# GpSimd's constants and the zeroing of the block states moved to the first microseconds, first statistics on half a batch row, and one gated product per PSUM bank in an adaLN block with a state-space mixer and routed experts

## The diff under test

- POOL's constants (`iota_b` to `lower`) move from behind `v_exponents(3)` to its first lines, ahead of its first wait.
- `rowsel` shrinks from 12 x 4 x 128 to 12 x 4; the product that uses it reads each of its columns 128 times (step 0).
- The zeroing of `SBk` leaves POOL. DVE does it in four instructions of 128 x 1024 behind its three first ones.
- `X[:, 0]` is loaded in two halves with a semaphore each. DVE's first statistics wait for the first half alone. The kernel factors (`coefficients`) and the wait for the first modulation rows go behind the statistics of the second half.
- ACT issues the loads of `lngc`, `lnbc` and `in_bias` later: one behind its three first exponentials, two behind the 16 exponentials of the kernel.
- The product with the gate is one instruction for each bank, not four.

```diff
-        rowsel = sb("rowsel", [3 * B, B, P], BF16)
+        rowsel = sb("rowsel", [3 * B, B], BF16)
...
-                sp.dma_start(X[:, 0], x[0].rearrange("(i p) d -> p i d", p=P)).then_inc(s_x0, 16)
+                for h in range(2):
+                    i = HT * h
+                    sp.dma_start(X[:, 0, i:i + HT],
+                                 x[0, i * P:(i + HT) * P].rearrange("(i p) d -> p i d", p=P)).then_inc(s_x0[h], 16)
...
+            count_up(iota_b[:], P, 0, 1, 0)
...
+            step.mark(g.memset(rowsel[:], 0.0))
+            for k in range(2):
+                step.mark(g.memset(seg[k][:], 1.0))
+            step.settle()
+            for n in range(3):
+                last = g.affine_select(out=rowsel[:], in_=rowsel[:], pattern=[[-1, B]],
+                                       compare_op=ALU.not_equal, fill=1.0, base=-B * n, channel_multiplier=1)
...
-            def zero_states(q):
-                n = QD // B
-                g.memset(SBk[:, n * q:n * q + n].rearrange("p g j m -> p (g j m)"), 0.0).then_inc(s_sbz, 1)
...
             rstd(1, 0, s_vh, s_rh, 2 * B - 1)
-            zero_states(0)
-            zero_states(1)
             pool.wait_ge(s_n, 6)
             rstd(1, 1, s_vh, s_rh, 2 * B)
             v_exponents(3)
-            zero_states(2)
-            zero_states(3)
...
+                act.dma_start(lngc[:], ln_g.rearrange("(d a) -> d a", a=1)).then_inc(s_lnw, 16)
...
             last.then_inc(s_ke, 1)
+            with nc.allow_non_contiguous_dma("small vectors"):
+                for dst, src in ((lnbc[:], ln_b.rearrange("(d a) -> d a", a=1)),
+                                 (in_bias[:], in_b.rearrange("(a e) -> a e", a=1))):
+                    act.dma_start(dst, src).then_inc(s_w1, 16)
...
             step.mark(v.memset(KP[:, P:2 * P], 0.0))
+            for q in range(B):
+                n = QD // B
+                v.memset(SBk[:, n * q:n * q + n].rearrange("p g j m -> p (g j m)"), 0.0).then_inc(s_sbz, 1)
...
+                if first:
+                    coefficients()
+                    dve.wait_ge(s_mod, B // 2)
...
-            dve.wait_ge(s_x0, 16)
+            dve.wait_ge(s_x0[0], 16)
             step.mark(row_stats(tiles(X, 0, 0), 0, 0))
             step.settle()
             row_means(0, 0).then_inc(s_vx, 1)
-            dve.wait_ge(s_mod, B // 2)
+            dve.wait_ge(s_x0[1], 16)
             modulate(0, 0, first=True)
...
-                for g4 in range(4):
-                    last = v.tensor_tensor(zk[:, g4], src[:, g4], zk[:, g4], ALU.mult)
-                last.then_inc(s_yz, 1)
+                v.tensor_tensor(zk, src, zk, ALU.mult).then_inc(s_yz, 1)
...
-                    m.matmul(proj_banks(q)[:, k, :].rearrange("p (a c) -> p a c", a=2)[:, :, 0:PJ], rowsel[:, b, :],
+                    m.matmul(proj_banks(q)[:, k, :].rearrange("p (a c) -> p a c", a=2)[:, :, 0:PJ],
+                             bc(rowsel[:, b:b + 1], [3 * B, P]),
```

More of the change, by code:

```diff
@@ L274, in adaln_program @@
         s_w1 = sem("in_vectors_loaded")
+        s_lnw = sem("norm_gain_loaded")
         s_w = sem("mixer_weights_loaded")
@@ L317, in adaln_program @@
         s_br = sem("bias_parts_in_rows")
-        s_x0 = sem("first_batch_row_loaded")
+        s_x0 = [sem(f"first_batch_row_loaded{h}") for h in range(2)]
         s_vx = sem("input_variances_ready")
@@ L498, in _ @@
             g.memset(ones3[:], 1.0).then_inc(s_one, 1)
+            count_up(iota_b[:], P, 0, 1, 0)
+            count_up(giota_b[:], MAX_TILES, 0, 1, 0)
+            count_up(tiota_b[:], NT, 0, 1, 0)
+            count_up(erev[:], E, E, -1, 0)
+            count_up(k128[:], IC, 0, P, 0)
+            count_up(giota[:], MAX_TILES, 0, 1, 0)
+            g.memset(one8[:], 1.0)
+            step.mark(g.memset(rowsel[:], 0.0))
[5 more added lines that the diff above has]
+                                       compare_op=ALU.not_equal, fill=1.0, base=-B * n, channel_multiplier=1)
+                if n < 2:
+                    step.mark(last)
+                    step.settle()
+            last.then_inc(s_sel, 1)
+            for k in range(2):
+                g.memset(seg[k][:, :, 0:1], 0.0)
+            g.affine_select(out=lower[:], in_=onesb[:], pattern=[[1, P]], compare_op=ALU.is_gt, fill=0.0,
+                            base=0, channel_multiplier=-1).then_inc(s_one, 1)
             pool.wait_ge(s_iota, 1)
@@ L656, in _ @@
             act.dma_start(inw, in_w.rearrange("(a p) d -> p a d", p=P)).then_inc(s_w0, 16)
[L657 to L661, removed]
             act.wait_ge(s_ssm, 32)
@@ L672, in _ @@
             last.then_inc(s_ke, 1)
+            with nc.allow_non_contiguous_dma("small vectors"):
+                for dst, src in ((lnbc[:], ln_b.rearrange("(d a) -> d a", a=1)),
+                                 (in_bias[:], in_b.rearrange("(a e) -> a e", a=1))):
+                    act.dma_start(dst, src).then_inc(s_w1, 16)
             a.activation(AQ[:], LAT[:], ACT.Exp, scale=float(P)).then_inc(s_aq, 1)
             act.wait_ge(s_iwt, 1)
-            act.wait_ge(s_w1, 48)
+            act.wait_ge(s_lnw, 16)
             a.copy(inwT[:], PS[:, 0, 0:2 * D]).then_inc(s_iwc, 1)
@@ L869, in _ @@
             v.tensor_tensor(scT[:], cT[:], ecT[:], ALU.mult).then_inc(s_silu, 1)
[L870 to L875, removed]
             def tiles(buf, b, h):
@@ L929, in modulate, with coefficients @@
                 step.mark(row_stats(dst, 1, h))
+            def coefficients():
+                dve.wait_ge(s_bcp, 32)
+                step.mark(v.tensor_scalar(CP[:], CP[:], DT[:, 0:1], None, ALU.mult))
+                step.settle()
+                step.mark(v.tensor_tensor(CB32[:, 0:NS], CP[:], BP[:], ALU.mult))
+                step.settle()
+                v.transpose(CBT[:], CB32[:]).then_inc(s_cb, 1)
             def three_parts(row, part_row, tmp):
@@ L1290, in _ @@
             pe.wait_ge(s_iwc, 1)
-            pe.wait_ge(s_w1, 48)
+            pe.wait_ge(s_w1, 32)
             m.matmul(PS[0:3, 4, 0:2 * D], bc(lnbc[:], [P, 3]), inwT[:], start=True, stop=False, skip_group_check=True)
@@ L1318, in in_products @@
                 last.then_inc(s_uz, 1)
-            pe.wait_ge(s_x0, 16)
+            pe.wait_ge(s_x0[0], 16)
             fill(1, X[:, 0, 0:HT].rearrange("p i d -> p (i d)"), 2)
```

## The computation

```python
mod = (silu(c) @ wmod).reshape(B, 6, 1, D)
sa, ca, ga, sb, cb, gb = (mod[:, k] for k in range(6))
h = layernorm(x) * (1 + ca) + sa

# mixer
hn = layernorm(h) * ln_g + ln_b
u, z = split(hn @ in_w.T + in_b)
k[l, d] = sum_n exp(l * log_A[d, n]) * C[d, n] * B[d, n] * dt[d]
y = causal_convolution(u, k) * silu(z)
x = x + ga * clip(y @ out_w.T + out_b + h, -10, 10)

# experts
h = layernorm(x) * (1 + cb) + sb
f = h @ W_proj + b_proj;  e = argmax(f @ W_gate)      # one expert for each token, 1024 places each
o = gelu(layernorm(f @ W1[e] + b1[e]) * ln1_g[e] + ln1_b[e]) @ W2[e] + b2[e]
x = x + gb * layernorm(o)
```

## Baseline

| | us |
|---|---|
| median of 3 runs (lowest, highest) | 300.12 (299.92, 300.75) |
| the profiled execution | 300.46 |
| its span, from the first to the last instruction | 297.6 |
| busy PE / DVE / ACT / POOL | 256.1 / 219.5 / 150.2 / 190.5 |

### One profiled run, no edit

How to read it: one execution, slowest core, us unless ns; L and a number is a source line. 1 busy time by engine, 2 the same in 40 slices (tenths; PEclk the granted TensorE clock), 3 DMA queues, 4 the chain that set the end, 5 groups by cost and what they waited for, 6 DMA issues and landing times.

```text
span 297.6 us, 6458 instructions
## 1 busy us (share of the span) xinstructions
PE 256.1 (86%) x1753; PEld 167.4 (56%) x1754; DVE 219.5 (74%) x895; ACT 150.2 (50%) x381; POOL 190.5 (64%) x229
## 2 busy tenths in 40 slices
PE   0998989798699999789679999999899989999730
PEld 0554655488686678564324666566556645665520
DVE  1799996998955999878626787777767776778630
ACT  3659765582332577719204564564545454545520
POOL 2489998800480566510577488888888888887561
PEclk9999999999899999959999999999999999999985
DMA  5930189921908989972032122222322232221000
GB/s 144 232 142 1 39 231 285 278 73 46 236 7 287 277 254 303 286 223 72 2 94 91 55 87 80 81 65 76 89 79 65 70 89 80 70 70 47 29 5 0
DMA packets 47297, 35.29 MB, mean 119 GB/s; under 512 B 4566, under 2 KB 42573, under 8 KB 47146
## 3 DMA queue, kind: packets, MB, share of 16 engines
q1 hardware_dynamic: 42296, 24.71, 30.2%
q0 software_dynamic: 3744, 9.77, 11.2%
q10 hardware_dynamic: 1234, 0.53, 0.8%
HBM read 24.34 MB, written 11.08 MB: 119 GB/s over the span
## 4 chain that ended last, share of the span: by engine, by line
POOL 29%; PE 27%; DVE 21%; issue 13%; ACT 3%; DMA 3%; SPq 1%; POOLq 0%; DVEq 0%; ACTq 0%
POOL out_dram L632 11%; POOL rs L642 8%; POOL rs L513 4%; PE PS L1438 3%; DVE Wst L1236 3%; DVE Wst L1225 3%; POOL SBk L624 3%; PE PS L1526 3%; PE PS L1411 2%; PE PS L1407 2%; DMA CP<-in_L_attn_C_param_dram 2%; DVE V L1219 2%; PE PS L1360 2%; PE PS L1509 2%; PE PS L1370 2%
## 5 line engine op out<-in xcount | busy, mean ns | idle before, releaser
L825 ACT ACTIVATE V<-PS,gb1T 128x128 f32<-128x128 f32 x156 | 58.8, 457 | 56.9 <-PE PS L1517 56.9
L624 POOL DMA_INDIRECT SBk<-rows,idgi x39 | 41.8, 1072 | 11.1 <-issue 7.7
L1219 DVE TENSOR_SCALAR V<-PS,mv,rs 128x512 f32<-128x512 f32 x39 | 31.5, 807 | 22.2 <-POOL rs L642 21.8
L1526 PE MATMUL PS<-BIG,V 128*128 x312 | 43.9, 283 | 3.4 <-DVE Wst L1225 1.8
L632 POOL DMA_INDIRECT out_dram<-Wst,idsi x39 | 39.7, 1017 | 11.1 <-DVE Wst L1236 7.4
L1526 PEld LDWEIGHTS PS<-BIG,V 128*128 128x128 f32 x312 | 41.5, 197 | 5.0 <-issue 4.5
L1509 PE MATMUL PS<-BIG,V 128*128 x78 | 40.6, 602 | 2.6 <-issue 2.6
L642 POOL TENSOR_TENSOR rs<-ve,half 128x2 f32<-128x2 f32 x42 | 30.5, 725 | 10.5 <-DVE ve L1240 9.6
L1209 DVE BATCH_NORM_STATS2 st<-PS 128x6 f32<-128x512 f32 x39 | 27.0, 693 | 6.2 <-PE PS L1511 5.8
L1517 PE MATMUL PS<-ident,V 128*128 128x128 f32 x156 | 25.6, 286 | 0.9 <-DVE V L1219 0.6
L589 POOL TENSOR_TENSOR Hh<-Hh,outb 128x1024 f32<-128x1024 f32 x4 | 9.5, 2402 | 19.5 <-ACT SBk L746 19.5
(11 more groups left out here) (256 smaller groups left out, 544.0 us busy)
## 6 DMA issues: line engine op xcount, KB each, us to landing
BIG<-k_pad SPq DMA_DIRECT2D x32, 256.0 KB, 5.6
X<-in_L_attn_x_dram SPq DMA_DIRECT2D x4, 512.0 KB, 6.8
BIG<-in_L_ffn_W_dram SPq DMA_DIRECT2D x1, 2048.0 KB, 9.7
rows<-GL SPq DMA_DIRECT2D x4, 512.0 KB, 5.0
rows<-Hh SPq DMA_DIRECT2D x8, 256.0 KB, 4.5
out_dram<-Hh SPq DMA_DIRECT2D x8, 256.0 KB, 4.2
rows<-U SPq DMA_DIRECT2D x4, 512.0 KB, 4.1
Wst<-la_rows SPq DMA_DIRECT2D x1, 1024.0 KB, 4.7
```

The source lines that it names most:

```text
L624: pool.indirect_dma_start(out=XG[:, u, :], out_offset=None, in_=rows, in_offset=bass.IndirectOffsetOnAxis(ap=idgi[:, t:t + 1], axis=0), bo ...
L825: a.activation(AT[:, u, k, :], PS[:, 3, P * k:P * k + P], ACT.Gelu, bias=gb1T[:, 1, bass.ds(e, 1), k], scale=gb1T[:, 0, bass.ds(e, 1), k]) ...
L1219: v.tensor_scalar(NH[:, w, :], PS[:, w, :], mv1[:, w, 0, 0:1], rs1[:, w, 0:1], ALU.subtract, ALU.mult).then_inc(s_nh, 1)
L1526: m.matmul(dst, AT[:, u, k, :], W2s[:, bass.ds(e, 1), k, :].rearrange("p a d -> p (a d)"), start=(k == 0), stop=False)
```

## Forecast, written ahead of the run

POOL's late zeroing and constants were taken to hold DVE, delaying its scan, costing PE a 2.45 us wait and a slow clock. Setup 0.25 plus stage 3's 2.86 gave 3.1 us: 297.0 us, range 295.3 to 299.2.

## Timing with the edit

The edit saved 1.3% of the run time.

| | before | after |
|---|---|---|
| median of 20 runs each, us | 300.39 | 297.01 |
| profiled execution, us | 300.46 | 297.14 |
| its span, us | 297.6 | 295.4 |

The ratio of the times is 0.9868, with a 95% interval of 0.9842 to 0.9893: 4.0 us less, 3.2 to 4.7. It leaves out slow executions, 7 of the 20 after (298.75 us and more, at a lower mean clock), while the medians are over all 20. The runs after go from 294.32 us, at a mean granted clock of 0.982, to 301.12 at 0.962, so the trace of one execution is read here stage by stage, not by its end.

The account below looks back on a forecast made before the run.

Parts of the forecast that it names:

- Setup: Work ahead of DVE's loop: moved constants and zeroing cost 0, the half-row load gains 0.25 us.
- DVE in stage 3: DVE's work ahead of the scan in stage 3 shortens by 2.7 us, between 1.5 and 3.1.
- (a): Stage 3, DVE: L965 and two small copies behind it, no longer held by POOL's zeroing, save 1.5 us.
- (b): Stage 3, DVE: four products beside POOL's constants, taking 1.29 us, save 0.3 us, between 0 and 0.6.
- (c): Stage 3, DVE: one round over the gates beside POOL's selects, taking 3.80 us, saves 0.9 us.
- What is late next: Stage 3, PE: inside(7) waits 1.3 us for the last Toeplitz transfer, leaving 2.86 of 4.15 us.
- Gated products: DVE's gated product as one instruction takes some 0.7 us a bank; worth 0, since PE's fill hides it.
- `rowsel`: Stage 4, PE: 16 weight loads with step 0 cost 0 to 3.4 us; taken as 0.
- the clock did not fall: Rival: PE's new transfer wait lowers the clock, costing 1.7 us (298.7), chance 0.22; or 3.7 us (300.7), chance 0.04.
- the transfer was not in time: Rival: inside(7) does not wait for its Toeplitz transfer; 4.4 us less, 295.7; chance 0.12.
- DVE was freed: Rival: something other than POOL's zeroing held L965, only the setup's 0.25 us is left, 299.9; chance 0.07.
- the weight loads were no slower: Rival: step-0 weight loads in stage 4 take 310 ns each, 3.4 us in all, 300.4; chance 0.05.

Follow-up runs that it names:

- POOL's part: The kernel before with POOL's constants moved to its first wait and the zeroing early on DVE, all else as before: ratio 0.9912 to the kernel before.
- the setup alone: The kernel before with only first statistics on half a batch row, coefficients behind them and ACT's small loads spread: ratio 0.9980 to the kernel before.
- either half of POOL's part: Two runs on the kernel before: only the zeroing moved to DVE, ratio 0.9930; only the constants moved to POOL's first wait, 0.9909.
- both kernels with the early loads: The changed kernel with the last two Toeplitz banks loaded once each slot is free: ratio 0.9975; the same with POOL's last V product earlier: 0.9915.

## Review

### Why the prediction was right, point by point

- The direction and the mechanism were right: POOL's part frees DVE, the wait at back(2) and the clock fall go, and the transfers of the last banks are late next. 297.0 was forecast, the median is 297.01; that it fits so well is luck. The sum of 3.1 us was 0.8 short by the gated turn (3.9) and 0.9 by the ratio (4.0, at least 3.2); its base was the median of 3 runs, 300.12, where 20 gave 300.39, and the median after is over all 20 runs, which the ratio is not.
- *Setup*: 0.25 forecast, 0.13 in the trace, 0.26 at the gated turn of the setup alone. The zeroing and POOL's constants cost nothing, as taken. The Trainium skill ("VectorE: DVE Perf Modes", "Zero memsets can be issued as uint32 (trn2)") gave 1.07 us for one zeroing by its cycle count; the starts in the trace are 1.07 apart (3.45, 4.52), though a row reads 0.91.
- *DVE in stage 3*: 2.7 forecast, 3.2 measured beyond the setup's 0.13, just over the bound of 3.1. (a) L970 to the four products now takes 0.39 us instead of 1.91: 1.5, as said. (b) The products fell from 1.29 to 0.89: 0.4, for 0.3. (c) A round over the gates fell from 3.80 to 2.59: 1.2, for 0.9; I had priced it by the second round with a row from elsewhere.
- *What is late next*: this step of the sum was mis-sized, 2.86 forecast and 3.73 measured. I let the last transfer land 7.1 us behind its issue, the longest of the earlier trace rows; it landed some 0.9 earlier (82.78). The sign named, one wait of 1 to 1.5 us, came as 0.65 ahead of `inside(7)` and 0.43 ahead of `inside(6)`. "A DVE saving of 1.5 would still leave PE at the transfer" was wrong by a little: with 1.6 PE came to `inside(7)` at 83.38 and did not wait.
- *Gated products*: 0.7 forecast, 1.15 measured; worth 0 as said, because the fill covers both. *`rowsel`*: weight loads of 94 ns on average, 95 in the earlier trace rows.
- The rivals: the clock did not fall behind waits of 0.43 and 0.65 us, the transfer was not in time, DVE was freed, and the weight loads were no slower.
- Not foreseen: that either half of POOL's part would bring three quarters of the gain, and what an earlier load would run into.

### What to carry to other kernels

When a small instruction takes as long as its neighbour on the other engine, look at whether the two end together, test it by moving the neighbour, and move that work to where the held engine waits anyway. A wait on PE that also costs the clock pays twice, so half of a cure can bring most of the gain. Before a bulk load is moved earlier, look at the instruction queue too: its transfers pass through the same transfer engines, and here a stop of PE went with one that came late.

### What the runs showed of the hardware

- The instruction queue carries transfers of 16 KB; with bulk data on the transfer engines one of them came 3 us late and PE stopped for 3.00, on no semaphore, in both kernels with the early loads. That the one caused the other is not shown beyond the two times and the edit, which moved nothing but the bulk loads. The Trainium skill ("Runtime: NRT & Kernel Launch", "Instruction fetch mechanics") describes these 16 KiB blocks and calls the cost of crossing one mostly hidden; if the stop is that cost, the trace disagrees, by 3.00 us beside bulk loads; stops of 0.3 to 0.9 on no semaphore stand in stage 3 of every kernel here.
- Behind PE's idle times of 2.43 to 3.00 us in stage 3 the clock went to 1.2 GHz; behind 1.53 and 1.54 there, and 1.59 at the end of stage 2, it stayed at 2.4.
- `nb`, with two inputs in the state buffer, took 1.85 us beside POOL's product and 0.16 beside POOL's zeroing (at 46.92 in the kernel before), while copies and scalings with one input were held by the zeroing. That agrees with the Trainium skill, "SBUF — State Buffer", "Who interferes with whom": an instruction of DVE with two inputs there contends with a GpSimd instruction that reads, not with one that only writes, and copies and scalings in a two-port mode contend with either. In which mode these ran no run shows.
- A stride of 512 bytes in the state buffer, of one input and the output, took DVE's product of 512 elements from 0.69 to 1.15 us.
